# A two-layer cross-attention and expert kernel: value products in column tiles, two norms in one, halves of the batch offset, and constant matmuls

### What does this kernel compute?

```python
x = x + xattn0(layernorm(x), ctx)         # 16 heads of 8 features, q/k/v/o with biases, softmax over 154
x = x + ffn0(layernorm(x))                # ffn0 works on z = layernorm(x) and returns z plus the experts' part
x = x + xattn1(layernorm(x), ctx, mask)   # one head of 128, masked, then cat(context, z) @ W_attn.T
x = x + ffn1(layernorm(x))                # 32 experts and a shared one, top 8 by sigmoid scores

def ffn0(z):                              # each of 8 experts picks its 128 best rows
    scores = softmax(z @ gate_w.T)
    vals, idx = top_k(scores.T, 128)
    y = layernorm(z[idx]) * ln_w + ln_b   # a second norm of an already normed row
    out = (gelu(y @ fc1.T + b1) @ fc2.T + b2) * vals
    return z.at[idx].add(out)

def ffn1(z):
    aff = sigmoid(z @ Wr + br)
    w = top8(aff) / (sum(top8(aff)) + 1e-9)
    shared = (silu(z @ Wg_s + bg_s) * (z @ Wu_s + bu_s)) @ Wd_s + bd_s
    routed = sum over e of w[:, e] * ((silu(z @ Wg[e] + bg[e]) * (z @ Wu[e] + bu[e])) @ Wd[e] + bd[e])
    return shared + routed
```

### Which lines change?

The value products of a quarter run as three rounds of four matmuls. Each of the four has 32 columns (two heads of 8 values and their sums) and writes its own 32 rows of the bank. The order of the blocks, their padding (two halves of five blocks) and the ring of exponents (eight for three) follow from that. The sums now stand beside the values, so the outputs are turned (rows to the partitions), divided there, and turned back. The norm of the already normed row is written as one norm with another variance: the same mean, and `v * (1 + EPS) + EPS * EPS` for the variance. Matmuls that had 1, 8, 16 or 26 rows get 128 or 77, with zeros. Slot numbers need four steps on DVE, and the picks of an expert group one instruction. In the second attention and the router the two halves of the batch are issued offset. The last loop is unrolled, goes through the first half of the batch three pairs ahead of the second, and uses no router weights for the shared expert. Matmuls on constants, whose results nothing reads, stand at several places in TensorE's program.

The core of the diff:

```diff
+SPLITS = 5
+STEPS = [(u, 0) for u in range(3)]
+for _u in range(PAIRS):
+    STEPS.append((_u, 1))
+    if _u + 3 < PAIRS:
+        STEPS.append((_u + 3, 0))
+ORDER = (0, 3, 5, 8, 1, 4, 6, 9, 2, 7)
+ROUNDS = (((0, 0, 0), (1, 1, 1), (2, 0, 2), (3, 1, 3)),
+          ((0, 1, 4), (1, 2, 5), (2, 1, 6), (3, 2, 7)),
+          ((0, 2, 8), (1, 0, 8), (2, 2, 9), (3, 0, 9)))
+RING = 8
...
             def aggregate(n, twice=False):
...
+                if twice:
+                    dve.tensor_scalar(vtwice[:, h], mv[:, h, :, 1], 1.0 + EPS, EPS * EPS, ALU.mult, ALU.add)\
+                        .then_inc(Z["twice_var"], 1)
...
-                link(dve.reciprocal(att[own, c0:c1], osb[other, c0:c1]))
-                dve.tensor_tensor(att[own, c0:c1], osb[own, c0:c1], att[own, c0:c1], ALU.mult)\
+                link(dve.reciprocal(rden[:, 4 * i0:4 * i1, :], turned_[:, :, 2 * DH:2 * DH + 2]))
+                dve.tensor_tensor(to, turned_[:, :, 0:2 * DH].rearrange("p n (h d) -> p n h d", h=2),
+                                  rden[:, 4 * i0:4 * i1, :, None].broadcast_to([P, n, 2, DH]), ALU.mult)\
                     .then_inc(Z["att_ready"], 1)
...
             q_lo(0)
             for i in range(TB):
                 maxima(0, i)
+            dve.wait_ge(L["x1"], 16)
+            norm(x, xn, TB, "xn_ready")
...
-            n = measure(x1, 0)
-            center(n, x1, y0, 0, "y0_ready")
+            n = measure(x1, 0, twice=True)
...
-            dve.wait_ge(Z["y0_ready"], TB)
-            norm(y0, xn, 0, "yh_ready")
...
-            center(n, x1, y0, TB, "y0_ready")
-            dve.wait_ge(Z["y0_ready"], T)
-            measure(y0, TB)
...
-                for e in range(g * n, (g + 1) * n):
-                    ins = dve.tensor_scalar(pick[:, t, e, :], const("iota"), slot[:, t, e:e + 1], None, ALU.is_equal)
-                ins.then_inc(Z["pick_ready"], 1)
+                dve.tensor_tensor(pick[:, t, g * n:(g + 1) * n, :], const("iota")[:, None, :].broadcast_to([P, n, P]),
+                                  slot[:, t, g * n:(g + 1) * n, None].broadcast_to([P, n, P]), ALU.is_equal)\
+                    .then_inc(Z["pick_ready"], 1)
...
+            def idle_work(n, to):
+                moving = pack[:, PACK["tri"][0]:PACK["group"][1]].bitcast(BF16)
+                for _ in range(n):
+                    pe.matmul(bank[:, to, :], onesb[:, :], moving, start=True, stop=True)
...
+            def early_work(n, to):
+                for _ in range(n):
+                    pe.matmul(bank[:, to, :], onesb[:, :], onesb[:, None, :].broadcast_to([P, 4, P]), start=True, stop=True)
+
+            pe.wait_ge(Z["consts_ready"], 3)
+            early_work(14, 7)
...
-                pe.wait_ge(Z["exp_done"], n + 1)
-                ins = pe.matmul(bank[:, 5, :], vaug[:, b, g, i, :], pT[:, n % 3, :], start=(i == 0),
-                                stop=(i == NBLK - 1))
+                pe.wait_ge(Z["exp_done"], c * NBLK + ROUNDS[r][-1][2] + 1)
+                for j, s, at in ROUNDS[r]:
+                    ins = pe.matmul(bank[32 * j:32 * j + 32, 5, :], vaug[:, b, g, 3 * j + s, :],
+                                    pT[:, (c * NBLK + at) % RING, :], start=(r == 0), stop=(r == len(ROUNDS) - 1))
+                ins.then_inc(Z["pv_done"], 1)
...
             turned(0)
+            early_work(2, 7)
             queries(0)
+            early_work(8, 7)
+            for i in range(TB):
+                rough(0, i)
+                if 1 <= i < TB - 1:
+                    early_work(4, 7)
...
             maxima(0)
-            scores(0, 0)
-            queries(1)
+            early_work(3, 5)
             for c in range(COMBOS):
                 for i in range(NBLK):
-                    if c * NBLK + i + 1 < COMBOS * NBLK:
-                        scores(c + (i + 1) // NBLK, (i + 1) % NBLK)
-                    if c + 1 < COMBOS:
-                        if i in ROUGH_AT:
-                            rough(c + 1, ROUGH_AT.index(i))
+                    scores(c, i)
+                    if c == 0 and i == 0:
+                        queries(1)
+                    if i == 5:
+                        attend(c, 0)
+                    if c + 1 < COMBOS and i in ROUGH_AT:
+                        rough(c + 1, ROUGH_AT.index(i))
+                    if c and i == 3:
+                        out_turned(c - 1)
...
-                    attend(c, i)
+                attend(c, 1)
+                if c + 1 < COMBOS:
+                    maxima(c + 1)
+                if c + 2 < COMBOS:
+                    queries(c + 2)
+                attend(c, 2)
...
             gate_turn(1)
+            idle_work(3, 5)
             logits(1)
+            idle_work(9, 5)
             score_rows(1)
...
                 pe.matmul(bank[:, 7, 0:1], groupb[:, :], okb[:, :], start=True, stop=True).then_inc(Z["nok_psum"], 1)
+                if k + 1 < len(SHIFTS):
+                    idle_work(5, 5)
...
             ins.then_inc(Z["pre_psum"], 1)
+            idle_work(6, 5)
...
                 ins.then_inc(Z["back_psum"], 1)
+            idle_work(12, 5)
...
+            inputs_turned(0)
+            cross_scores(0)
+            own_part(0)
+            inputs_turned(1)
+            cross_scores(1)
+            exponents_turned(0)
+            own_part(1)
+            pe.wait_ge(Z["cw_ready"], 1)
+            context_part(0)
+            exponents_turned(1)
+            context_part(1)
+            idle_work(4, 5)
+            ffn_input_turned(0)
+            router_logits(0)
+            gate_and_up(0)
+            ffn_input_turned(1)
+            router_logits(1)
+            gate_and_up(1)
+            router_turned(0)
+            gate_and_up(2)
+            down(0)
+            router_weights(1)
+            down_bias(0)
+            router_weights(2)
+            for k in range(3, NSTEP):
+                if k == 5:
+                    router_turned(1)
+                gate_and_up(k)
+                if k == 5:
+                    down_bias(1)
+                router_weights(k)
+                down(k - 2)
+            down(NSTEP - 2)
+            result_turned(0)
+            down(NSTEP - 1)
+            result_turned(1)
```

More of the change, by code:

```diff
@@ L19 @@
 SK = 154
+SH = SK // 2
 HEADS, DH = 16, 8
 HH = HEADS // 2
-FLAT = HH * SK
-NBLK = -(-FLAT // P)
+HALF = HH // 2 * SK
+HBLK = -(-HALF // P)
+NBLK = 2 * HBLK
+SPAN = NBLK // 2 * P + HALF
 HW = HH * DH
@@ L30 @@
 PAIRS = E1 // 2 + 1
-LOOPS = PAIRS // 3
+SPLITS = 5
+SIGMOIDS = 2
+STEPS = [(u, 0) for u in range(3)]
[3 more added lines that the diff above has]
+        STEPS.append((_u + 3, 0))
+NSTEP = len(STEPS)
+LAST = {b: max(k for k in range(NSTEP) if STEPS[k][1] == b) for b in range(B)}
 GW = 3 * P + P
@@ L99, in build @@
         pack = sb("pack", [P, NPACK])
-        rows = sb("rows", [1, E0 * D + E1])
+        rows = sb("rows", [P, E0 * D + E1])
         gate = sb("gate", [P, E0])
@@ L110, in build @@
         ident = const("ident")
-        br_row = rows[0:1, E0 * D:]
+        br_row = rows[:, E0 * D:]
         b1 = const("b1").rearrange("p (e f) -> p e f", e=E0)
@@ L223, in build, with indicators, heads, own_heads @@
         block = ctx.enter_context(nc.Block())
[L225 to L229, removed]
+        def indicators(copy, b):
+            v = vaug[:, b].rearrange("p g (q s) c -> p (g q) s c", q=2)[:, :, :, 2 * DH:4 * DH]
+            own = const("vones").rearrange("p (s c) -> p s c", s=6)
+            copy(v, own[:, None].broadcast_to([P, 4, 6, 2 * DH])).then_inc(Z["ones_ready"], 1)
+        def heads(v):
+            return v.rearrange("p (q c) -> p q c", q=2)[:, :, 0:HALF].rearrange("p q (h k) -> p q h k", h=HH // 2)
+        def own_heads(rows):
+            return const("headmask")[0:rows, :].rearrange("p (q h) -> p q h", q=2)[:, :, :, None]\
+                .broadcast_to([rows, 2, HH // 2, SK])
         @block.sync
@@ L244, in _ @@
             sp.dma_start(bd[:, :], bd_d).then_inc(L["bd"], 16)
+            sp.wait_ge(Z["cleared"], 1)
+            sp.dma_start(rows[0:1, :], rows_d).then_inc(L["rows"], 16)
             for n in range(3):
                 sp.dma_start(rec[:, n, :], rec_d[n]).then_inc(Z["rec_ready%d" % n], 16)
[L248 to L254, removed]
+            for n in range(3, PAIRS):
                 sp.wait_ge(Z["split_ready"], n - 2)
@@ L293, in expand @@
                     pool.wait_ge(Z["expanded"], expansions[0] - 1)
[L294 to L297, removed]
+                pool.tensor_tensor(heads(dst[0:rows, c % 2, :]),
+                                   f32(src[0:rows, g, b, None, None, :]).broadcast_to([rows, 2, HH // 2, SK]),
+                                   own_heads(rows), ALU.mult).then_inc(Z["expanded"], 1)
             def values(b):
-                pool.wait_ge(Z["vraw_ready"], 3 * (b + 1))
+                pool.wait_ge(Z["vraw_ready"], 2 * (b + 1))
                 for g in range(2):
[L303 to L308, removed]
+                    for j in range(2):
```

(167 more changed lines are left out.)

566 lines of the change are left out of this document (276 added, 290 removed).

### What did one profiled run look like?

How to read it: one execution, slowest core, us unless ns; L and a number is a source line. 1 busy time by engine, 2 the same in 40 slices (tenths; PEclk the granted TensorE clock), 3 DMA queues, 4 the chain that set the end, 5 groups by cost and what they waited for, 6 DMA issues and landing times.

```text
span 329.2 us, 3644 instructions
## 1 busy us (share of the span) xinstructions
PE 270.8 (82%) x1122; PEld 188.4 (57%) x1122; DVE 205.1 (62%) x498; ACT 132.9 (40%) x254; POOL 79.7 (24%) x94
## 2 busy tenths in 40 slices
PE   0688779999999550179999974996989999999994
PEld 0375445645555430155766653764848888888882
DVE  2574833628567678796723316635655888888884
ACT  1545314454354325014223323733424556555562
POOL 2452522080001126000008002002002444554410
PEclk9999959999999655559799997855578999999999
DMA  8940000000000000000002100000000221122001
GB/s 263 422 167 0 2 0 0 1 0 2 1 0 0 0 2 0 1 0 0 2 0 43 56 0 1 2 0 0 0 0 2 65 64 42 54 64 64 0 0 64
DMA packets 4432, 11.39 MB, mean 35 GB/s; under 512 B 761, under 2 KB 1081, under 8 KB 4162
## 3 DMA queue, kind: packets, MB, share of 16 engines
q1 hardware_dynamic: 4114, 10.46, 9.8%
q10 hardware_dynamic: 304, 0.76, 0.7%
HBM read 10.69 MB, written 0.52 MB: 34 GB/s over the span
## 4 chain that ended last, share of the span: by engine, by line
PE 70%; DVE 14%; issue 7%; ACT 4%; POOL 2%; DMA 2%; ACTq 0%; DVEq 0%; POOLq 0%
PE bank L1102 9%; PE bank L1372 5%; PE bank L1374 5%; PE bank L1373 5%; PE bank L999 4%; DVE att L559 3%; PE bank L1059 3%; PE bank L1282 3%; PE bank L1272 3%; PE bank L1380 3%; PE bank L1411 2%; PE bank L1414 2%; PE bank L1412 2%; PE bank L1089 2%; DMA ctx<-in_ctx 2%
## 5 line engine op out<-in xcount | busy, mean ns | idle before, releaser
L1102 PE MATMUL bank<-arena_c 128*128 128x512 f32 x80 | 42.3, 612 | 1.2 <-ACT osb L802 1.2
L961 ACT ACTIVATE arena_d<-bank,bias 128x512 f32<-128x512 f32 x34 | 23.4, 688 | 37.1 <-PE bank L1374 37.1
L728 DVE SCALAR_TENSOR_TENSOR arena_d<-bank,bias,arena_d 128x512 f32<-128x512 f32 x34 | 25.5, 751 | 15.8 <-PE bank L1380 15.6
L272 POOL TENSOR_TENSOR rstd<-vareps,neghalf 128x4 f32<-128x4 f32 x10 | 10.1, 1010 | 103.9 <-DVE vareps L415 103.9
L847 ACT ACTIVATE arena_c<-bank 128x512 f32<-128x512 f32 x40 | 23.8, 596 | 23.1 <-PE bank L1090 23.0
L454 DVE TENSOR_REDUCE smax<-bank 128x8 f32<-128x1232 f32 x16 | 22.9, 1439 | 14.2 <-PE bank L1059 14.1
L1089 PE MATMUL bank<-arena_a 128*128 128x512 f32 x40 | 31.1, 777 | 0.8 <-issue 0.7
L356 POOL CAST arena_b<-rec 128x512 fp32r<-128x512 f32 x17 | 16.7, 985 | 54.3 <-PE bank L1414 44.5
L1372 PE MATMUL bank<-arena_b 128*128 128x512 f32 x68 | 28.1, 413 | 0.0
L1374 PE MATMUL bank<-arena_b 128*128 128x512 f32 x68 | 27.9, 410 | 0.0
L1373 PE MATMUL bank<-arena_b 128*128 128x512 f32 x68 | 27.7, 407 | 0.0
(11 more groups left out here) (239 smaller groups left out, 548.9 us busy)
## 6 DMA issues: line engine op xcount, KB each, us to landing
rec<-in_rec SPq DMA_DIRECT2D x17, 257.0 KB, 2.8
arena_d<-in_fc SPq DMA_DIRECT2D x1, 2048.0 KB, 10.2
fc<-in_fc SPq DMA_DIRECT2D x1, 2048.0 KB, 14.5
x<-in_x SPq DMA_DIRECT2D x2, 256.0 KB, 5.4
out<-x SPq DMA_DIRECT2D x2, 256.0 KB, 2.0
pack<-in_pack ACTq DMA_DIRECT2D x1, 396.0 KB, 4.5
watt<-in_watt SPq DMA_DIRECT2D x1, 384.0 KB, 5.9
ctx<-in_ctx ACTq DMA_DIRECT2D x1, 308.0 KB, 6.5
```

Source lines behind the costliest of these rows:

```text
L728: dve.scalar_tensor_tensor(gu[:, c, :], bank[:, 2 + c, :], bias[:, u, 1:2], sil[:, c, :], ALU.add, ALU.mult).then_inc(Z["gu_ready"], 1)
L961: act.activation(sil[:, c, :], bank[:, c, :], ACT.Silu, bias=bias[:, u, 0:1]).then_inc(Z["sil_ready"], 1)
L1102: ins = pe.matmul(bank[:, 5, :], vaug[:, b, g, i, :], pT[:, n % 3, :], start=(i == 0), stop=(i == NBLK - 1))
```

### How long did it take before?

| what | value |
|---|---|
| time, median of 3 runs | 324.13 us (323.87 to 325.22) |
| span of the profiled execution | 329.2 us |
| TensorE matmuls busy | 270.8 us (82%), 1122 records |
| DVE busy | 205.1 us (62%) |
| ACT busy | 132.9 us (40%) |
| POOL busy | 79.7 us (24%) |
| chain that ended last | TensorE 70%, DVE 14%, issue 7%, ACT 4% |

### What was expected?

TensorE was taken to bound the attention and fill the loop, with low clock and small-step chains between. Gains of 22, 6, 9 and 2 us sum to 39 of 324.1, so 285 us, range 270 to 299.

### Faster or slower?

The kernel now needs 13.4% less time.

The changed kernel took 283.69 us (median; 279.8 to 285.55), the kernel before 324.65 us (323.87 to 325.22). The ratio is 0.8662, with a 95% interval of 0.8614 to 0.871, so about 43 us were gained.

The account below looks back on a forecast made before the run.

Parts of the forecast that it names:

- the column tiles of the first attention: First attention: 12 rounds of four side-by-side 32-column matmuls, 11 to 14 us in all for about 34; stretch 22 us less.
- the added turns of outputs: First attention: turning the outputs costs some 4 us of TensorE, whose work still falls by 16 to 19 us.
- the norm moved ahead of the scores: First attention: second norm issued before the scores, counted within the 22 us off this stage; no size of its own.
- shorter divisions: First attention: the wide reciprocals of DVE shrink, counted within the 22 us; no size of its own.
- Projection, thresholds and slots: 106.6 to 150.6 us: shorter centring, slot and pick steps, and a constant stream keeping the clock up; 6 us off.
- the offset halves: 197.1 to 247.9 us: staggered halves let the expert loop begin before the second half's router; 9 us off.
- The loop: Last expert loop: full on TensorE (72.9 of 72.9 us), loses only four matmuls; with the staggered end 2 us off.
- The stated way to be slower: Rounds' matmuls run serially (41 us for 34) and about 100 constant matmuls delay real work: about 330 us; slower given 0.03.

### Why was the prediction right, and which of its steps were not?

**The main cause is the column tiles of the first attention: 22.4 of about 43 us.** TensorE bounded that stretch (73.8 of 80.1 us busy before). With the four 32-column matmuls of a round in four column groups a round took 1.00 us; with the same four in one column group it took 3.55 us, the attention 89.9 us for 58.7, and the kernel 0.9616 of the time before for 0.8662, which is 31 us more. The 40 full-width products of the kernel before cost 40 x 0.86 = 34.4 us; 12 rounds of 1.00 us cost 12.0 us, and the stretch went from 81.1 to 58.7 us. The prediction priced a round at 0.9 to 1.2 us and the stretch at 22 us less: right in mechanism and size. Its smaller terms there were off: it took 4 us for the added turns of outputs and so only 16 to 19 us less work for TensorE, and made up the rest with the norm moved ahead of the scores and shorter divisions. TensorE's busy time fell by 20.7 us, and less its value products the stretch is 46.7 us before and after, so these smaller parts cancel; none was tried by itself. The Trainium skill, on its page "TensorE: Matmul & The Clock Gate", section "Why this matters for your kernels", gives 2.38 times for three such tiles; the trace agrees in kind, with 3.55 times for four.

**Projection, thresholds and slots: 6 us forecast, 5.6 us in the traces.** The granted clock rose from 0.57 to 0.91 there, but without any constant matmul the stretch took 40.4 us for 38.3, so the constant stream is only some 2 us of it. The eight counting rounds took 17.1 us before and after, and 16.8 us without the constants; DVE is busy for 14.5 of the 17.1 us, and constant matmuls between the rounds buy nothing. The other 3.5 us lie before and behind the rounds, where the norm, the slot numbers and the picks were changed; which of them pays was not tried.

**The step that failed: the cause named for the second attention and the router.** The prediction gave 9 us there to the offset halves. The stretch from the experts to the loop gained 10.8 us, but with both halves put in step again the kernel took 0.8707 of the time before for 0.8662, no resolved difference: the stretch grew by 3.5 us, at a lower clock (0.87 for 0.94), and the loop behind it shrank by 1.9 us. With the offset the second router's DVE work stands between the loop's first steps. What the prediction did not price is the depth of the matmuls. With the matmuls of 1, 8 and 26 rows put back, all else kept, the kernel took 293.8 us, some 12 us more by the ratio; the expert stretch rose from 40.4 to 45.1 us and the one after it from 27.5 to 32.9 us. Without constant matmuls the same edit cost 9.5 us, and 2.9 us in the stretch after the experts. So depth is worth 3 to 5 us of the 10.8. The clock has a part too: the stretch ran at 0.65 before and at 0.94 after, and constant matmuls put into the kernel before shortened it to 34.7 us, at 0.83. In the profile before:

```profile
core 0: us, PE busy (x) PEld busy (x) DVE busy (x) ACT busy (x) POOL busy (x), PEclk, DMA share, GB/s
197.15:235.70 38.55, 30.43 (x127) 22.45 (x127) 20.72 (x92) 15.99 (x40) 4.44 (x6) 0.65 0.00 1
```

These parts overlap, and the runs do not divide the 10.8 us among them.

Alternating matmuls of 128 and 26 rows started 0.42 us apart, two of 77 rows 0.22 us, both at a granted clock of 1.00. The traces show the delay at each change of depth, and not what the array does in it. The Trainium skill, on its page "TensorEngine Tiling (Array Packing)", section "Key Properties", says that a change of tiling mode drains the engine; 0.2 us more from start to start would fit that, but no run here shows that a matmul of few rows is such a change.

**Terms that were left out.** The forecast put nothing on the experts, and they gained 6.3 us: 4.7 us by depth and 1.6 us with the clock. With few rows they take 45.1 us at a granted clock of 1.00, and 46.7 us at 0.96 once the constant matmuls are left out as well, which is what the kernel before shows:

```profile
150.55:197.15 46.60, 44.91 (x238) 31.26 (x239) 20.30 (x58) 13.88 (x43) 6.62 (x12) 0.96 0.07 18
```

Constant matmuls alone, put into the kernel before, gave 45.1 us at 1.00 too. In the changed kernel the experts run at 1.00 and take 40.4 us with or without them. The forecast put nothing on the start either, and it gained 3.1 us; without constant matmuls it took 26.3 us for 22.4, and constant matmuls alone brought it from 25.5 to 22.7 us in the kernel before. So the constant matmuls do pay, about 12 us in all (293.0 us without them), but spread over start, attention, thresholds, second attention and loop.

**The loop: 2 us forecast, 1.0 us measured.** TensorE was and is full in it but for its first steps (busy for 72.9 of the last 72.9 us before, and for 63.65 of 63.65 us after).

**The sum.** Forecast were 39 us less and 285 us; about 43 us less by the ratio and 283.7 us were measured. The number is right partly by luck: 9 us of forecast gain were credited to the offset, which shows no resolved gain, and two gains of 6.3 and 3.1 us were not in the sum. The stated way to be slower, one matmul of a round after another plus constant matmuls in the way, was priced at 330 us; with the rounds in series (42.6 us for the 41 that were priced) the kernel took 312 us and was still faster than before.

**What stays open.** Put into the kernel before, constant matmuls at corresponding places brought only 1 to 7 us (ratio 0.9872, interval 0.9775 to 0.9968), for 12 us in the changed kernel; the attention and the stretch up to the experts did not gain there. How the 10.8 us of the second attention divide into depth, clock and order stays open. The closed-form norm, the shorter slot numbers and the single-instruction picks were not tried by themselves.

### What carries over to other kernels?

Where TensorE bounds a stretch and the outputs have few columns, put them in different column groups: four float32 matmuls of 32 columns and 512 moving columns then took 1.00 us here, where one of full width took 0.86 us. Beside the clock, look for matmuls of a few rows among deep ones: read the distances between starts in the timeline, and pad the few rows with zeros or split the depth evenly (154 rows as 77 and 77 here). Before offsetting two halves, look where the work that it moves lands: here 1.9 of 3.5 us came back in the loop.

### What was not expected of the hardware?

At a granted clock of 1.00, matmuls of 128 moving columns in float32 started 0.42 us apart when 128 and 26 rows alternated, and 0.22 us apart at 77 rows. More rows for the few-row matmuls are worth about 12 us of this kernel, and 9.5 us of it without constant matmuls. In the start the granted-clock column read 0.99 without constant matmuls and 1.00 with them, while the same four matmuls took 2.39 us and 1.30 us. Scores of 128 and 72 rows alternate without such a delay; in the changed kernel they start 0.23 to 0.24 us apart:

```profile
63.38 0.40 PE L1143 MATMUL bank<-arena_a 128*128 128x512 f32 x1
63.61 0.40 PE L1144 MATMUL bank<-arena_a 72*128 72x512 f32 x1
63.85 0.40 PE L1143 MATMUL bank<-arena_a 128*128 128x512 f32 x1
64.09 0.40 PE L1144 MATMUL bank<-arena_a 72*128 72x512 f32 x1
```
